# Whole fp32 matmuls in place of rounded pairs of products in a DLRM tower, with a thirteenth held table and two buffers of rows

## What was changed

- The held tables and layer 1's weights, pairs and dense features are no longer split. Each product is one plain fp32 matmul, where a table's chunk had two fp32r matmuls and a layer-1 piece three. The rounding on ScalarE and the subtractions on VectorE go.
- Thirteen tables are held instead of twelve, and 13 are gathered instead of 14. Their one-hot arrays have five slots instead of four.
- Rows and grams have a buffer for each of a turn's two tiles.
- ScalarE copies both halves of the grams; VectorE only compares.
- In each turn after the first, GpSimd waits at four set places for a gram or for landed gathers, beside the waits for free rows.

```diff
-NUM_HOT = 12
+NUM_HOT = 13
...
-    SLOTS = 4
-    AHEAD = 4
+    SLOTS = 5
...
-    GROUPS = [list(range(g, min(g + 4, NR))) for g in range(0, NR, 4)]
+    ENDS = (0, 4, 7, 11, NR)
+    GROUPS = [list(range(a, b)) for a, b in zip(ENDS, ENDS[1:])]
     NG = len(GROUPS)
     IDS_A = SLOTS
-
-    HOT = [[f, f + 1] for f in range(0, NH - 2, 2)] + [[NH - 2], [NH - 1]]
+    HOT = [list(range(f, min(f + 2, NH))) for f in range(0, NH, 2)]
...
-    STEPS = (TILE0[:7] + [("round_pairs",)] + TILE0[7:] + [("layer", "1a"), ("gram", 0)] + TILE1[:1]
+    STEPS = (TILE0 + [("layer", "1a"), ("gram", 0)] + TILE1[:1]
...
-        rows = sb("rows", [P, NR, D])
+        rows = [sb(f"rows{t}", [P, NR, D]) for t in range(2)]
         feats = sb("feats", [D, 2, P, NF])
-        dense_hi = sb("dense_hi", [D, SB], fp32r)
-        dense_lo = sb("dense_lo", [D, SB], fp32r)
-        gram = sb("gram", [P, NJ * P])
-
+        dense_sb = sb("dense_sb", [D, SB])
+        gram = [sb(f"gram{t}", [P, NJ * P]) for t in range(2)]
...
-        hot_hi = sb("hot_hi", [P, NH, HC, D], fp32r)
-        onehot = [sb(f"onehot{n}", [P, HC, SB], fp32r) for n in range(SLOTS)]
+        held = sb("held", [P, NH, HC, D])
+        onehot = [sb(f"onehot{n}", [P, HC, SB]) for n in range(SLOTS)]
...
         def wait_rows_free(eng, s, t, g):
 
-            if t == 1:
-                wait_rows(eng, s, 0, g)
-            elif s > 0:
-                wait_rows(eng, s - 1, 1, g)
-
-        def wait_gathered(eng, s, t, g):
-
-            eng.wait_ge(gathered[t][g], 16 * (sum(f > 0 for f in GROUPS[g]) - 1) * (s + 1))
+            if s > 0:
+                wait_rows(eng, s - 1, t, g)
 
         def copy_gram(eng, copy, h, s, t, first):
-            dst = gram[0:NJ, :].rearrange("i (j q h k) -> i j q h k", j=NJ, q=4, h=2)
-
-            if t == 1:
-                eng.wait_ge(pairs_in[0], MOVED * (s + 1))
-            elif not first:
-                eng.wait_ge(pairs_in[1], MOVED * s)
+            dst = gram[t][0:NJ, :].rearrange("i (j q h k) -> i j q h k", j=NJ, q=4, h=2)
+
+            if not first:
...
             def load_table(f):
                 src = hot_tables[f].rearrange("(p c) d -> p c d", c=HC)
                 for a, b in ((0, 112), (112, HP_ROWS)):
-                    sp.dma_start(hot_raw[a:b, f, :, :], src[a:b, :, :]).then_inc(raw_in[f], 16)
+                    sp.dma_start(held[a:b, f, :, :], src[a:b, :, :]).then_inc(held_in[f], 16)
...
+            load_dense(0, 1)
...
                 if s + 1 < TURNS:
                     load_ids(s + 1, 0)
                 wait_gram(s, 0)
...
                 if s + 1 < TURNS:
                     load_ids(s + 1, 1)
                     load_dense(s + 1, 0)
+                    load_dense(s + 1, 1)
                 wait_gram(s, 1)
                 move_pairs(sp, 1, PIECES if s + 1 < TURNS else LAST_HERE)
...
             def wait_landed(s, t, g):
 
-                if g > 0:
-                    wait_gathered(pool, s, t, g - 1)
-                elif t == 0:
-                    wait_gathered(pool, s - 1, 1, NG - 1)
+                pool.wait_ge(gathered[t][g], 16 * sum(f > 0 for f in GROUPS[g]) * (s + 1))
+
+            def wait_gram(s, t):
+
+                pool.wait_ge(gram_done[1], 2 * s + t + 1)
 
             pool.wait_ge(idx_in, 16)
             for s in range(TURNS):
                 for t in range(2):
                     for g, features in enumerate(GROUPS):
                         wait_rows_free(pool, s, t, g)
-                        if s > 0:
-                            wait_landed(s, t, g)
-                        if s > 0 and t == 0 and g == 1:
-
-                            pool.wait_ge(gram_done[1], 2 * s)
+                        if s > 0 and (t, g) == (0, 2):
+                            wait_gram(s - 1, 0)
+                        elif s > 0 and (t, g) == (1, 0):
+                            wait_gram(s - 1, 1)
+                        elif s > 0 and (t, g) == (1, 2):
+                            wait_landed(s, 1, 1)
+                        elif s > 0 and (t, g) == (0, 0):
+                            wait_landed(s - 1, 1, NG - 1)
                         for f in features:
                             if f > 0:
                                 pool.indirect_dma_start(
-                                    out=rows[:, f, :], out_offset=None, in_=tables[f - 1],
+                                    out=rows[t][:, f, :], out_offset=None, in_=tables[f - 1],
                                     in_offset=bass.IndirectOffsetOnAxis(ap=idx[:, 2 * s + t, f - 1:f], axis=0),
-                                ).then_inc((gathered_last if f == features[-1] else gathered)[t][g], 16)
+                                ).then_inc(gathered[t][g], 16)
...
-            nc.vector.memset(pairs[:, :, :], 0.0).then_inc(zeroed, 1)
             dve.wait_ge(row_numbers, 1)
-            for f in range(SLOTS):
+            for f in range(NH):
                 compare(0, f, True)
-                rest(f)
-            turn(0, True, False)
-            with dve.Fori(1, TURNS - 1) as s:
-                turn(s, False, False)
-            turn(TURNS - 1, False, True)
-            rest_of_pairs(TURNS - 1)
+            with dve.Fori(1, TURNS) as s:
+                for f in range(NH):
+                    compare(s, f, False)
...
-            def round_dense(s):
+            def copy_dense(s):
                 for t in range(2):
                     wait_feats(act, s, "rows", t, 0)
-                copy(dense_hi[:, :], feats[:, :, :, 0].rearrange("d t n -> d (t n)")).then_inc(dense_rounded, 1)
+                copy(dense_sb[:, :], feats[:, :, :, 0].rearrange("d t n -> d (t n)")).then_inc(dense_copied, 1)
...
                     elif kind == "gram":
-                        copy_gram(act, copy, 0, s, *n, first)
+                        for h in range(2):
+                            copy_gram(act, copy, h, s, *n, first)
                     elif kind == "dense":
-                        round_dense(s)
-                    elif kind == "round_pairs" and not first:
-                        round_pairs(s - 1)
+                        copy_dense(s)
                     elif kind == "layer" and not first:
                         layers[n[0]](s - 1)
...
-                for m, f in enumerate(HOT[u]):
+                for f in HOT[u]:
                     pe.wait_ge(compared, NH * s + f + 1)
-                    for part in (hot_hi, hot_lo):
-                        if first:
-                            pe.wait_ge(hot_rounded if part is hot_hi else hot_split, f + 1)
-                        for c in range(HC):
-                            mm = nc.tensor.matmul(psum[:, bank, m * SB:(m + 1) * SB],
-                                                  part[0:HP_ROWS, f, c, :],
-                                                  onehot[f % SLOTS][0:HP_ROWS, c, :],
-                                                  start=(part is hot_hi and c == 0),
-                                                  stop=(part is hot_lo and c == HC - 1))
+                    if first:
+                        pe.wait_ge(held_in[f], 32)
+                    for c in range(HC):
+                        mm = nc.tensor.matmul(psum[:, bank, (f % 2) * SB:(f % 2 + 1) * SB],
+                                              held[0:HP_ROWS, f, c, :], onehot[f % SLOTS][0:HP_ROWS, c, :],
+                                              start=(c == 0), stop=(c == HC - 1))
                     mm.then_inc(hot_done, 1)
...
                 z = (n - 1) % (ZC + 1)
-                if n == 0:
-                    rows_in, x_hi, x_lo = D, dense_hi[:, :], dense_lo[:, :]
-                else:
-                    rows_in, x_hi, x_lo = FILL[z], pairs_hi[0:FILL[z], z, :], pairs_lo[0:FILL[z], z, :]
-                w_hi, w_lo = (w[0:rows_in, z, c * P:(c + 1) * P] for w in (w1_hi, w1_lo))
-                nc.tensor.matmul(o, w_hi, x_hi, start=(n == 0), stop=False)
-                nc.tensor.matmul(o, w_hi, x_lo, start=False, stop=False)
-                return nc.tensor.matmul(o, w_lo, x_hi, start=False, stop=(n == ZC))
+                rows_in, x = (D, dense_sb[:, :]) if n == 0 else (FILL[z], pairs[0:FILL[z], z, :])
+                return nc.tensor.matmul(o, w1_sb[0:rows_in, z, c * P:(c + 1) * P], x, start=(n == 0), stop=(n == ZC))
+
+            def wait_pairs(s):
+                for t in range(2):
+                    pe.wait_ge(pairs_in[t], MOVED * (s + 1))
...
             def layer1a(s):
-                pe.wait_ge(pairs_split, s + 1)
-                pe.wait_ge(dense_split, s + 1)
-                pe.wait_ge(w1_split, 1)
+                wait_pairs(s)
+                pe.wait_ge(dense_copied, s + 1)
+                pe.wait_ge(w1_in, 16)
```

More of the change, by code:

```diff
@@ L3 @@
 from contextlib import ExitStack
-NUM_HOT = 12
+NUM_HOT = 13
 def dlrm_tower(nc, ids, dense, tables, ident, hot_ids, hot_tables, hot_rows, w1, b1, w2, b2, w3, out):
     fp32 = mybir.dt.float32
-    fp32r = mybir.dt.float32r
     i16 = mybir.dt.int16
```

(104 more changed lines are left out.)

1 line of the change is left out of this document (removed).

## The computation

```python
e = jnp.stack([tbl_0[ids[:, 0]], ..., tbl_25[ids[:, 25]]], axis=1)   # 2048 x 26 x 128
combined = jnp.concatenate([dense[:, None, :], e], axis=1)           # 2048 x 27 x 128
inter = jnp.einsum('bfd,bgd->bfg', combined, combined)
z = inter[:, iu, ju]                       # the 351 pairs above the diagonal
h = jnp.concatenate([z, dense], axis=1)    # 2048 x 479
h = jnp.maximum(h @ W_top1 + b_top1, 0.0)  # 479 x 512
h = jnp.maximum(h @ W_top2 + b_top2, 0.0)  # 512 x 256
y = h @ W_top3                             # 256 x 1
```

## The kernel as it stood

| | |
|---|---|
| median of 3 executions | 478.13 us (472.47, 478.13, 485.36) |
| profiled execution | 472.28 us, span 470.5 us |
| mean granted TensorE clock | 0.931 of full speed |
| TensorE matmul (PE) busy | 381.6 us, 81% of the span, 6416 instructions |
| TensorE weight load (PEld) busy | 350.7 us, 75% |
| VectorE (DVE) busy | 281.0 us, 60% |
| GpSimd (POOL) busy | 221.8 us, 47% |
| ScalarE (ACT) busy | 160.0 us, 34% |
| chain that ended last | PE 71%, issue 13%, DMA 6% |

### Its profile

The page is one execution under the profiler, slowest core; times in us unless marked ns, Lnnn a source line. Parts: engine busy times, 40 slices in busy tenths (PEclk is TensorE's granted clock), DMA queues, the critical chain, the costliest instruction groups (busy, mean ns, idle before and its releaser), DMA issues.

```text
span 470.5 us, 14516 instructions
## 1 busy us (share of the span) xinstructions
PE 381.6 (81%) x6416; PEld 350.7 (75%) x6416; DVE 281.0 (60%) x190; ACT 160.0 (34%) x271; POOL 221.8 (47%) x228
## 2 busy tenths in 40 slices
PE   1876677877869899698988699698997789798937
PEld 1865576877769798697878588696897678698735
DVE  3999685915549376582795156491888257481220
ACT  2464521423303252224522243133433143134422
POOL 5878135642265525564257623663266633664000
PEclk9999898897997999799999979799999989799969
DMA  7996032210222113211231113221142113211000
GB/s 191 271 260 202 15 97 61 70 41 23 77 62 69 43 31 99 70 44 28 82 85 39 47 33 90 58 62 33 41 113 56 40 37 87 54 50 33 17 16 2
DMA packets 22607, 33.30 MB, mean 71 GB/s; under 512 B 6111, under 2 KB 14943, under 8 KB 22587
## 3 DMA queue, kind: packets, MB, share of 16 engines
q1 hardware_dynamic: 15234, 18.26, 14.0%
q0 software_dynamic: 7168, 14.69, 12.4%
q10 hardware_dynamic: 186, 0.09, 0.1%
HBM read 29.93 MB, written 0.01 MB: 64 GB/s over the span
## 4 chain that ended last, share of the span: by engine, by line
PE 71%; issue 13%; DMA 6%; SPq 4%; another core or an unknown queue 2%; ACT 2%; POOL 1%; DVE 1%; ACTq 0%
PE psum L478 39%; PE psum L504 10%; PE psum L493 6%; PE psum L561 5%; DMA lows<-table 4%; PE psum L517 4%; PE psum L518 3%; PE psum L519 3%; SPq L183 2%; PE psum L569 1%; SPq L216 1%; ACT feats L356 1%; DMA rows<-table,idx 1%; DMA pairs<-gram 1%
## 5 line engine op out<-in xcount | busy, mean ns | idle before, releaser
L272 POOL DMA_INDIRECT rows<-table,idx x224 | 221.6, 989 | 208.9 <-issue 69.0
L297 DVE TENSOR_TENSOR onehot<-ids_b,psum 125x2048 fp32r<-125x2048 int16 x96 | 216.5, 2283 | 58.6 <-remote 34.3
L478 PE MATMUL psum<-onehot,hot_hi 125*128 125x256 f32 x768 | 121.8, 297 | 36.3 <-issue 34.0
L356 ACT ACTIVATE feats<-psum 128x512 f32<-128x512 f32 (+2 forms) x120 | 81.6, 709 | 200.1 <-remote 107.0
L478 PEld LDWEIGHTS psum<-onehot,hot_hi 125*128 125x128 f32 x768 | 105.7, 199 | 43.3 <-issue 40.1
L478 PE MATMUL psum<-onehot,hot_lo 125*128 125x256 f32 x768 | 119.2, 297 | 7.9 <-issue 7.7
L478 PEld LDWEIGHTS psum<-onehot,hot_lo 125*128 125x128 f32 x768 | 106.5, 202 | 15.1 <-issue 14.0
L280 DVE COPY gram<-psum 26x416 f32<-26x416 f32 x64 | 37.4, 584 | 98.5 <-PE psum L504 79.9
L504 PE MATMUL psum<-feats 128*26 128x26 f32 x4096 | 50.0, 196 | 22.6 <-issue 18.7
L504 PEld LDWEIGHTS psum<-feats 128*26 128x26 f32 x4096 | 44.9, 107 | 29.8 <-issue 25.4
L356 ACT ACTIVATE gram<-psum 26x416 f32<-26x416 f32 (+1 forms) x72 | 35.5, 494 | 37.4 <-DMA pairs<-gram 27.7
(11 more groups left out here) (24 smaller groups left out, 120.2 us busy)
## 6 DMA issues: line engine op xcount, KB each, us to landing
lows<-table SPq DMA_DIRECT2D x12, 448.0 KB
ids_b<-hot_ids SPq DMA_DIRECT2D x8, 512.0 KB
rows<-table,idx POOLq DMA_INDIRECT x224, 2.5
ids_b<-hot_ids SPq DMA_DIRECT2D x8, 256.0 KB
rows<-dense SPq DMA_DIRECT2D x16, 64.0 KB
lows<-w SPq DMA_DIRECT2D x1, 1024.0 KB
lows<-table SPq DMA_DIRECT2D x12, 52.0 KB
pairs<-gram SPq DMA_DIRECT2D x16, 39.0 KB
```

The lines of the kernel that those rows point to most:

```text
L272: pool.indirect_dma_start(out=rows[:, f, :], out_offset=None, in_=tables[f - 1], in_offset=bass.IndirectOffsetOnAxis(ap=idx[:, 2 * s + t, ...
L297: nc.vector.tensor_tensor(onehot[f % SLOTS][0:HP_ROWS, :, :], ids_b[0:HP_ROWS, f:f + 1, :].to_broadcast([HP_ROWS, HC, SB]), psum[0:HP_ROWS ...
L356: return nc.scalar.activation(o, x, ACT.Copy)
L478: mm = nc.tensor.matmul(psum[:, bank, m * SB:(m + 1) * SB], part[0:HP_ROWS, f, c, :], onehot[f % SLOTS][0:HP_ROWS, c, :], start=(part is h ...
```

## Measured

Change in run time: +28.2%.

The kernel became slower: 605.78 us (median of ten executions, 599.85 to 607.67) against 472.75 us for the kernel before (ten executions too), a ratio of 1.2817 with a 95% interval of 1.2757 to 1.2878. The forecast said slower, at 552 us and at most 577 us. The direction and its reason held, the size was 54 us short.

A forecast was written before the change was run, and what follows sets the result against it. TensorE was taken to bound the turns: 10 us of start, 58 for the first turn, 462 for seven turns of 66 and 25 for the end sum to 555 us, taken as 552, range 533 to 577 us.

The forecast's parts named there:

- TensorE bounds the turn, and a whole matmul costs 1.76 times two rounded ones: Held tables on TensorE: 0.418 us per whole matmul against 0.238 us; per turn from 22.8 to 43.5 us.
- The rival: Held tables: a whole matmul's instruction keeps 0.119 us, TensorE needs about 43 us a turn, time near 395 us; faster 0.03.
- The old holes are covered by longer matmuls; a turn takes 66 us: Steady turn on TensorE: longer matmuls cover most of 12 us of holes, giving 63.5 us of work in 66 us.
- Two buffers and the removed rounding lie off the path: VectorE's comparisons (30 us a turn) and the gathers (33 us) fit under TensorE's turn, so these free no time that counts.
- The first turn takes 58 us: First turn: the first matmul already starts at 10.4 us, a table then takes 3.3 us, so about 58 us.

## Review

### Why the direction was right and the size was not

**The main cause is the price of a whole fp32 matmul in the held tables.** A chunk of a table was two rounded matmuls at 0.119 us each, 0.238 us; it is now one fp32 matmul, which the trace shows as two instructions at 0.214 us each, 0.43 us. With 13 tables of 8 chunks that is 44.5 us of a turn, against 22.8 us for 12 tables before. With two rounded matmuls for a chunk put back in the changed kernel (without the subtraction on VectorE), it took 458.67 us instead of 605.78 us, and was a little faster than the kernel before (ratio 0.9757). With whole matmuls of the held tables alone in the kernel before, that one took 534.66 instead of 471.39 us.

The rest of the change (the thirteenth table, layer 1, the second buffers, ScalarE's gram copies, GpSimd's stops) costs nothing on balance beside rounded matmuls, but beside whole ones it adds 71 us, from 534.66 to 605.78 us. A steady turn goes from 60.9 to 67.7 us, of which 3.4 us are the price of the thirteenth table and 1.2 us that of whole matmuls in layer 1; the first turn goes from 62.3 to 87.8 us. These two prices are read from the traces; no part of the rest was tried alone.

The Trainium skill ("FP8 and Floating Point Precision", section TensorE Precision Notes) says that a true fp32 product takes four passes through the array. This case comes near it: 0.43 us against 0.119 us for one rounded matmul is a factor of 3.6.

By the measured factor, whole fp32 saves time at this shape only against four or more rounded matmuls, and here it replaced two; layer 1's three became one, for 6.9 us a turn against 5.7 us.

Point by point:

- *TensorE bounds the turn, and a whole matmul costs 1.76 times two rounded ones.* Right: measured 1.80, and TensorE is busy for 65.1 of 67.7 us in a steady turn. The rival, that an instruction of a whole matmul keeps the rounded pace of 0.119 us, is out: it took 0.214 us.
- *The old holes are covered by longer matmuls; a turn takes 66 us.* Nearly right for a steady turn, 67.7 to 68.8 us. The pace had been taken from layer 2, 3.32 us for 16 instructions or 0.209 us; the held tables run at 0.214 us, which is 1.2 us a turn. About 2.6 us of holes stay, in the grams.
- *Two buffers and the removed rounding lie off the path.* Right in steady turns, wrong in the first one: the second buffer of rows let GpSimd issue all 26 gathers of the first turn without a pause.
- *The first turn takes 58 us.* This is the step that failed: it took 87.8 us, 30 us more, and the second turn 74.9 us, 9 us more. The forecast had put nothing there for delays in a turn in which GpSimd runs ahead. It came to 555 us by its own sum and the profile's span is 601.7 us. Of these 47 us the first turn makes 30, the second 9, the other six together 10, and the start and the end give 2 back.

**What the first turn lost.** Between 24 and 40 us TensorE ran nine matmul instructions in 16 us, which loses 14 us. Some 18 instructions, the first ones of the turn and the first ones behind that stretch, ran 0.43 us apart, half as fast as the others, which is about 4 us; the granted clock read 0.50 in the stretch, the lower of its two levels, and 1.00 at the start. The two grams took 4.6 and 11.2 us, where a gram at its pace takes 2.3 us; in the second one the matmuls came one at a time for 7 us. Together these make some 29 of the 30 us.

The stretch belongs to the changed schedule and not to whole matmuls: with rounded matmuls put back it was there (first turn 72.6 us), and with whole matmuls in the old schedule it was not (62.3 us). It is tied to the run of gathers: with the table loads spread out and the DMA engines at 0.23 to 0.53 of their time it stayed (602.44 us); with the second tile's gathers put behind the first tile's transposes it went (596.73 us); with gathers kept out of the second gram too, 19 of them ran on end in the second turn, and it came there (from 93 us on, the turn 97.2 us); and with no run over seven gathers in the first turn it came nowhere, the first turn took 76.0 us, and the kernel 593.43 us with a ratio of 1.2475 against 1.2817. This accounts for 12 of the 30 us. Of the rest most lies in the grams, which took 9.1 and 11.2 us there. In the run that kept gathers out of the second gram the first turn was down to 68.9 us, so some 19 of the 30 us depend on where gathers run.

How the gathers do it is open. TensorE, ScalarE and VectorE were held up together, and ScalarE and VectorE went on in the same instant; late semaphores or late instructions would both look like that. The Trainium skill ("Runtime: NRT & Kernel Launch", section Instruction fetch mechanics) says that an engine's instructions come through a DMA queue of its own. The trace of the changed kernel has no packet of an instruction queue from 20 to 45 us, and TensorE went on without gaps from 40.2 us; so nothing in it points to late instructions in this stretch. That semaphores were late is not shown either. In the kernel before a first turn with 17 gathers on end showed no such stretch, and its gathers were spaced wider, partly 2.1 us apart where the changed kernel has 1.25 us; that difference was not tried.

**Where the price partly came back.** Whole matmuls of the held tables alone in the kernel before should have cost 146 us by price and cost 63 us. In a turn there TensorE was busy for 47.0 of 53.5 us before and for 60.8 of 60.9 us after: the pauses between the short rounded matmuls are covered by the longer ones. The changed schedule had fewer such holes to give back: with rounded matmuls it had turns of 47.7 to 52.2 us after the first two.

### What to carry to other kernels

Before replacing split products by whole fp32 ones, read the pace of both forms from neighbouring starts in the trace, in instructions and not in matmuls of the program, and compare per product. Size the first turn of a loop by itself, with what the change lets other engines start early; a second buffer also takes away a pause. When adding a stop to a gathering engine, check that the later stops still bite, since a condition that is already met stops nothing.

### What was not expected of the hardware

- A run of gathers of GpSimd holds up TensorE, ScalarE and VectorE: some 11 to 16 gathers into a run issued 1.25 us apart, matmuls came at one in 0.7 to 3.5 us, with the DMA engines at full load or at 0.23 to 0.53 of it. It did so to whole and to rounded matmuls of the held tables. Runs of 13 or 14 with a pause behind them, at the start, and runs of seven did not; with the second tile's gathers put behind the first tile's transposes, a second run of 13, from 41.8 to 57.8 us, left the matmuls of the held tables at their pace and let ScalarE wait for 11.8 us. In the kernel before, 17 gathers spaced partly 2.1 us apart did not do it.
- Grams (matmuls about 9 ns apart) came in pieces beside much shorter runs: with gathers beside it a gram of the first turn took some 12 us, from 78.6 to 90.4 us with one pause of GpSimd put into the first turn, and 6.5 us, from 71.9 to 78.4 us, with a second pause that kept the gathers away from it.
